# Attention with a quantised product behind it: products with v for two key tiles at a time, in every second slot

### What is the reference?

```python
def attn(x, wq, bq, wk, bk, wv, bv, wo, bo):
    q, k, v = (split_heads(x @ w + b) for w, b in ((wq, bq), (wk, bk), (wv, bv)))
    q, k = rope(q, k)
    a = softmax(einsum('bhqd,bhkd->bhqk', q, k) * 16 ** -0.5, axis=-1)
    y = einsum('bhqk,bhkd->bhqd', a, v)
    return merge_heads(y) @ wo + bo

def ffn(x, rhs):                       # int8 product
    s, r = absmax(x, axis=2) / 127, absmax(rhs, axis=0) / 127
    return (round(x / s) @ round(rhs / r)) * s * r

x = x + attn(layernorm(x), ...)        # x: (16, 512, 256) float32
out = x + ffn(layernorm(x), rhs)
```

### What was edited?

- Products with v: in odd slots only, for two key tiles in a row (eight matmuls), so a quad has two such runs in place of four. The late place for the first tile goes. The first pair of a quad starts in slot 5 behind the quad's first slot, where it was slot 4.
- The copy of y_acc on ScalarE moves from the end of every slot 3 of four to the next slot, behind its first exponential.
- Place C is gone. Units are put anew into A and E of odd and even slots; ScalarE and VectorE evict them at the same places. In an even slot without a unit in A, the second pair of scores stands ahead of the third scoresT matmul (it was every fourth slot).
- The rotation, rounding, gathering and normalising steps move by up to a slot, and bo's sum moves from offset 30 to 32, where k's rotation of a later batch was at offset 31 (-17) and still is.

```diff
-LOAD_X, LN1_STATS, LN1_APPLY = -37, -34, -30
+LOAD_X, LN1_STATS, LN1_APPLY = -37, -33, -30
 ROPE_Q, ROPE_K = -20, -17
-TAKE_PART = ((-17, -14), (-13, -12))
-REST = ((-15, -13), (-12, -12))
-STACK = ((-14, -13), (-12, -11), (-10, -10))
+TAKE_PART = ((-17, -15), (-13, -11))
+REST = ((-15, -13), (-12, -11))
+STACK = ((-15, -14), (-12, -10), (-11, -9))
 ROWMAX = -7
-GATHER, RECIP, PUT, SPREAD = (13, 20), (15, 23), (17, 24), (22, 25)
-SCALE_Y = 28
+GATHER, RECIP, PUT, SPREAD = (14, 21), (16, 24), (18, 25), (23, 26)
+SCALE_Y = 29
-LOAD_RES, ADD_BO = 29, 30
-LN2_REUSE, LN2_FIRST, LN2_SECOND, LN2_APPLY = 33, 34, 35, 36
+LOAD_RES, ADD_BO = 28, 32
+LN2_REUSE, LN2_FIRST, LN2_SECOND, LN2_APPLY = 33, 34, 36, 37
...
-    [("xT", 0, -25, A), ("xT", 1, -25, E)]
-    + [("q", 0, -24, E), ("q", 1, -22, A), ("q", 2, -21, A), ("q", 3, -20, E)]
-    + [("k", n, -19 + n, E) for n in range(4)]
-    + [("v", n, -13 + n, E) for n in range(4)]
+    [("xT", 0, -26, E), ("xT", 1, -25, E)]
+    + [("q", 0, -24, A), ("q", 1, -24, E), ("q", 2, -20, E), ("q", 3, -19, E)]
+    + [("k", 0, -18, A), ("k", 1, -18, E), ("k", 2, -17, E), ("k", 3, -16, A)]
+    + [("v", 0, -12, A), ("v", 1, -12, E), ("v", 2, -11, E), ("v", 3, -10, A)]
     + [("maxT", g, 4 * g - 3, A) for g in range(QUADS)]
-    + [("wo", 0, 33, E), ("wo", 1, 34, A), ("wo", 2, 34, E), ("wo", 3, 35, A)]
+    + [("wo", 0, 33, E), ("wo", 1, 34, A), ("wo", 2, 34, E), ("wo", 3, 35, E)]
...
 def quad_step(slot):
-    g, kt = divmod((slot - 4) % 16, 4)
-    return g, kt, 4 * g + 4 + kt
+    g, pair = divmod((slot - 5) % 16 // 2, 2)
+    return g, 2 * pair, 4 * g + 5 + 2 * pair
...
@@ ScalarE, move_products
-                    b = batch_at(s, 4 * g + 7)
-                    if b is not None and s < END - 1:
+                    b = batch_at(s, 4 * g + 8)
+                    if b is not None:
...
@@ ScalarE, slot
                 exp(s, 0)
-                if s % 4 == 0:
-                    unit(s - 1, E)
+                move_products(s)
                 exp(s, 1)
                 unit(s, A)
                 take_parts(s, 0)
...
-                unit(s, C)
                 take_parts(s, 1)
                 exp(s, 3)
-                if s % 4 == 3:
-                    move_products(s)
-                else:
-                    unit(s, E)
+                unit(s, E)
...
@@ VectorE, slot
                 row_maxima(s, 1)
-                unit(s, C)
+                unit(s, E)
                 ln1_sums_of(s, 1)
-                unit(s, E)
+                quant_scale(batch_at(s, QUANT_MAX))
                 normalise_y(s)
-                quant_scale(batch_at(s, QUANT_MAX))
...
@@ TensorE
-            def products_with_v(s, late):
-                g, kt, offset = quad_step(s)
+            def products_with_v(s):
+                g, first, offset = quad_step(s)
                 b = batch_at(s, offset)
-                if b is None or late != (kt == 0):
+                if b is None or s % 2 == 0:
                     return
-                if kt < 2:
-                    wait(pe, exp_done, 64 * b + 16 * (g + 1) - (TT - 1 if kt == 0 else 0))
-                if kt == 0:
+                if first == 0:
+                    wait(pe, exp_done, 64 * b + 16 * (g + 1))
                     wait(pe, y_moved, 4 * b + g)
-                for j in range(4):
-                    h = 4 * g + j
-                    last = nc.tensor.matmul(y_acc[LANE * j:LANE * j + VW, :], v_ones[:, b % 2, kt, h, :],
-                                            probs[:, h % 8, kt, :], start=(kt == 0), stop=(kt == TT - 1))
-                if kt == TT - 1:
+                for kt in (first, first + 1):
+                    for j in range(4):
+                        h = 4 * g + j
+                        last = nc.tensor.matmul(y_acc[LANE * j:LANE * j + VW, :], v_ones[:, b % 2, kt, h, :],
+                                                probs[:, h % 8, kt, :], start=(kt == 0), stop=(kt == TT - 1))
+                if first == 2:
                     last.then_inc(pv_done, 1)

             def slot(s):
                 transposed_scores(s, 0)
                 row_scores(s, 0)
                 transposed_scores(s, 1)
-                products_with_v(s, False)
+                products_with_v(s)
                 unit(s, A)
-                if s % 4 == 0:
+                if s % 2 == 0 and UNIT_AT.get((s, A)) is None:
                     row_scores(s, 1)
                     transposed_scores(s, 2)
                 else:
                     transposed_scores(s, 2)
                     row_scores(s, 1)
-                products_with_v(s, True)
-                unit(s, C)
                 transposed_scores(s, 3)
                 unit(s, E)
```

More of the change, by code:

```diff
@@ L50 @@
 AHEAD = ("xT", "q", "k", "v")
-A, C, E = range(3)
+A, E = range(2)
 UNITS = (
-    [("xT", 0, -25, A), ("xT", 1, -25, E)]
-    + [("q", 0, -24, E), ("q", 1, -22, A), ("q", 2, -21, A), ("q", 3, -20, E)]
-    + [("k", n, -19 + n, E) for n in range(4)]
-    + [("v", n, -13 + n, E) for n in range(4)]
+    [("xT", 0, -26, E), ("xT", 1, -25, E)]
+    + [("q", 0, -24, A), ("q", 1, -24, E), ("q", 2, -20, E), ("q", 3, -19, E)]
+    + [("k", 0, -18, A), ("k", 1, -18, E), ("k", 2, -17, E), ("k", 3, -16, A)]
+    + [("v", 0, -12, A), ("v", 1, -12, E), ("v", 2, -11, E), ("v", 3, -10, A)]
     + [("maxT", g, 4 * g - 3, A) for g in range(QUADS)]
-    + [("wo", 0, 33, E), ("wo", 1, 34, A), ("wo", 2, 34, E), ("wo", 3, 35, A)]
+    + [("wo", 0, 33, E), ("wo", 1, 34, A), ("wo", 2, 34, E), ("wo", 3, 35, E)]
     + [("xqT", 0, 41, E), ("ffn", 0, 42, E), ("ffn", 1, 43, E)]
 )
-RHS_UNITS = [("rhs", 0, 1, E), ("rhs", 1, 3, A), ("rhs", 2, 9, C)]
+RHS_UNITS = [("rhs", 0, 1, E), ("rhs", 1, 3, E), ("rhs", 2, 9, E)]
 LAST = B - 1
-NEXT_TO_LAST = {SCALE_Y: 26, LOAD_RES: 12, ADD_BO: 15, LN2_REUSE: 27, LN2_FIRST: 28, LN2_SECOND: 29, LN2_APPLY: 30}
+NEXT_TO_LAST = {SCALE_Y: 27, LOAD_RES: 13, ADD_BO: 17, LN2_REUSE: 27, LN2_FIRST: 28, LN2_SECOND: 29, LN2_APPLY: 30}
 NEXT_TO_LAST_WO = [(28, A), (28, E), (29, A), (29, E)]
@@ L978, in _ @@
                     scale_last(0, 0, 0, TT)
-                if s == 16 * LAST + 12:
+                if s == 16 * LAST + 13:
                     invert_last(1, 0, 0, TT)
@@ L1262, in _ @@
                     spread_last(0, 0, 0, TT)
-                if s == 16 * LAST + 12:
+                if s == 16 * LAST + 13:
                     turn_last(1, 0, 0, TT)
-                if s == 16 * LAST + 13:
-                    spread_last(1, 0, 0, TT)
                 if s == 16 * LAST + 14:
                     wo_last(0, 0)
+                    spread_last(1, 0, 0, TT)
             turn_last(2, 0, 0, TT)
```

### What does the profiler show before the change?

The page is one execution under the profiler, slowest core; times in us unless marked ns, Lnnn a source line. Parts: engine busy times, 40 slices in busy tenths (PEclk is TensorE's granted clock), DMA queues, the critical chain, the costliest instruction groups (busy, mean ns, idle before and its releaser), DMA issues.

```text
span 1095.1 us, 16576 instructions
## 1 busy us (share of the span) xinstructions
PE 1044.6 (95%) x5694; PEld 451.7 (41%) x5694; DVE 856.3 (78%) x1204; ACT 753.1 (69%) x1442; POOL 605.9 (55%) x648
## 2 busy tenths in 40 slices
PE   7579999999999999999999999999999999998986
PEld 5233333444444444444444444444444444432333
DVE  6596767788788878878887878788887888788756
ACT  2157777777677777777777777777777777776661
POOL 2271444739285574829567582947658293853141
PEclk9689999999999999999999999999999999999998
DMA  4312042323324243332324322341433233243011
GB/s 140 112 60 77 12 137 60 109 68 107 100 69 124 75 117 62 107 96 82 117 68 131 83 84 86 97 120 51 136 79 98 72 107 88 57 130 89 21 50 39
DMA packets 95078, 96.24 MB, mean 88 GB/s; under 512 B 15251, under 2 KB 90899, under 8 KB 94995
## 3 DMA queue, kind: packets, MB, share of 16 engines
q1 hardware_dynamic: 91682, 92.31, 29.4%
q10 hardware_dynamic: 3312, 2.89, 0.9%
HBM read 27.00 MB, written 8.88 MB: 33 GB/s over the span
## 4 chain that ended last, share of the span: by engine, by line
PE 88%; DVE 5%; DMA 2%; POOL 2%; ACT 1%; issue 1%; SPq 1%; DVEq 0%; POOLq 0%; ACTq 0%
PE y_acc L1197 22%; PE scoresT L1164 20%; PE scores L1179 19%; PE shared L1148 11%; PE shared L1139 10%; PE shared L1109 2%; DVE rowmax L872 1%; PE shared L1105 1%; PE shared L1132 1%; DMA yT<-recips 1%; PE scores L1252 1%; DMA xn<-in_L_attn_x_dram 1%; PE scores L1085 0%; ACT parts L585 0%; POOL xn L470 0%
## 5 line engine op out<-in xcount | busy, mean ns | idle before, releaser
L872 DVE TENSOR_REDUCE rowmax<-scores 128x2 f32<-128x1024 f32 x512 | 616.0, 1218 | 151.4 <-PE scores L1179 149.1
L640 ACT ACTIVATE probs<-scoresT 128x512 f32<-128x512 f32 x1024 | 595.8, 603 | 150.9 <-PE scoresT L1164 135.4
L1164 PE MATMUL scoresT<-q_stack,k_stack 98*128 98x512 bf16 x1024 | 389.3, 383 | 10.2 <-ACT probs L640 5.3
L1179 PE MATMUL scores<-k_stack,q_stack 96*128 96x512 bf16 x1024 | 307.9, 382 | 7.3 <-DVE rowmax L872 7.3
L1197 PE MATMUL y_acc<-probs,v_ones 128*17 128x512 f32 x2016 | 266.1, 600 | 0.0
L1164 PEld LDWEIGHTS scoresT<-q_stack,k_stack 98*128 98x128 bf16 x1024 | 98.4, 97 | 212.7 <-ACT probs L640 141.7
L1179 PEld LDWEIGHTS scores<-k_stack,q_stack 96*128 96x128 bf16 x1024 | 98.8, 99 | 113.2 <-DVE rowmax L872 18.0
L523 POOL TENSOR_TENSOR f<-x,f 128x1024 f32<-128x1024 f32 x14 | 33.4, 2386 | 154.6 <-DVE f L855 154.6
L624 ACT ACTIVATE qk<-shared,bqk 128x256 f32<-128x256 f32 x120 | 57.2, 477 | 76.7 <-PE shared L1139 76.7
L509 POOL TENSOR_SCALAR f<-f,f_inv 128x256 f32<-128x256 f32 x56 | 25.9, 482 | 119.4 <-DVE f_inv L940 119.4
L533 POOL TENSOR_TENSOR parts<-qk,cos_sb 128x512 f32<-128x512 f32 x30 | 50.2, 1673 | 54.5 <-ACT qk L624 54.5
(11 more groups left out here) (161 smaller groups left out, 951.7 us busy)
## 6 DMA issues: line engine op xcount, KB each, us to landing
q_stack<-parts SPq DMA_DIRECT2D x192, 128.0 KB
k_stack<-parts SPq DMA_DIRECT2D x186, 128.0 KB
xn<-in_L_attn_x_dram SPq DMA_DIRECT2D x16, 512.0 KB, 4.1
y_raw<-y_quad SPq DMA_DIRECT2D x120, 64.0 KB
yT<-recips SPq DMA_DIRECT2D x30, 256.0 KB
x<-in_L_attn_x_dram SPq DMA_DIRECT2D x15, 512.0 KB, 4.3
out_dram<-f SPq DMA_DIRECT2D x14, 512.0 KB, 5.2
q_stack<-maxparts SPq DMA_DIRECT2D x128, 4.0 KB, 2.6
```

The source lines that it names most:

```text
L640: nc.scalar.activation(probs[:, h % 8, kt, :], scoresT[kt % 2][:, :], ACT.Exp, scale=SCALE).then_inc(exp_done, 1)
L872: nc.vector.tensor_reduce(rowmax[:, g % 2, col:col + 2], scores[pair][:, :, :], AX.X, ALU.max).then_inc(rowmax_done, 1)
L1164: nc.tensor.matmul(scoresT[kt % 2][:, :], k_stack[:, b % 2, h, kt * P:(kt + 1) * P], q_stack[:, b % 2, h, :], start=True, stop=True).then_ ...
L1179: last = nc.tensor.matmul(scores[pair][:, u, :], q_stack[0:ROWS, b % 2, h, qt * P:(qt + 1) * P], k_stack[0:ROWS, b % 2, h, :], start=True, ...
```

### What were the times without the change?

| | |
|---|---|
| time, median of 3 runs (lowest to highest) | 1095.83 us (1094.44 to 1097.75) |
| profiled execution, own time | 1096.93 us |
| its span in the trace | 1095.1 us |
| TensorE matmul, busy | 1044.6 us (95%) |
| VectorE, busy | 856.3 us (78%) |
| ScalarE, busy | 753.1 us (69%) |
| GpSimd, busy | 605.9 us (55%) |
| mean granted TensorE clock | 0.980 |
| TensorE's share of the chain that ended last | 88% |

### What was expected?

The prediction took TensorE to bound the kernel: 1095.8 us, less 25 for joined runs of products, plus 13 for stalls at y's copy, gives 1084 us, between 1066 and 1103, with a 0.60 chance of faster.

### What happened to the run time?

New time over old: 1.0247, so slower.

| | before | after |
|---|---|---|
| time, median | 1095.13 us (4 runs, 1093.95 to 1097.75) | 1122.21 us (4 runs, 1121.88 to 1122.70) |
| ratio, 95% interval | | 1.0247 (1.0234 to 1.0259) |
| span of the profiled execution | 1095.1 us | 1120.9 us |
| TensorE in the chain that ended last | 88% | 66% (GpSimd 17%, ScalarE 9%) |
| mean granted TensorE clock | 0.980 | 0.965 |

A forecast was written before the change was run, and what follows sets the result against it.

The forecast's parts named there:

- the joined runs: On TensorE, joining two runs of products with v drops eight entries and exits a batch, 1.6 us, about 25 us in all.
- y's copy: On ScalarE behind an even slot's first exponential, it delays the fourth scoresT matmul: 0.4 us for two slots a batch, 13 us.
- only moved: Units in the slots: the change only moves them; the sum gives this no time of its own.
- The way to the other side: All four copies a batch stall TensorE 0.6 us, ScalarE's evictions behind: 38 us against 25 saved, 1109 us; slower given 0.25.

### Why was the prediction wrong?

It forecast 1084 us, faster, within 1066 to 1103; the changed kernel took 1122.21 us, 2.5% slower.

- **The main cause.** The change made two engines wait for GpSimd's queue. It put ScalarE's first rounding of k one slot nearer to k's rotation, and it put bo's sum, which VectorE needs to evict wo's first unit, behind the rotation instead of ahead of it. GpSimd needs 5.08 us from the last eviction of k to the rotation's end, then 2.77 us for bo's sum. TensorE stops three times a batch, in the slot with wo's first unit: 0.85 and 0.18 us for exponentials stuck behind the rounding and 0.72 us for the bank that VectorE can't empty without bo's sum. With both moves undone, and all the rest of the change kept, the kernel took 1080.91 us: the two moves together cost 41.3 us, falls of the clock included.
- **One delay, not two.** With bo's sum alone put back it took 1120.33 us, with the rounding alone 1118.91. Undone singly, each hands its time to the other: the sum ahead lengthens ScalarE's wait from 1.25 to 1.99 us, and the later rounding lets TensorE reach the wait for the sum sooner, 2.09 us where it was 0.72.
- **The step that failed.** The sum had two terms, the joined runs and y's copy, and put all else that the change moves at nothing; of the units it says that they are only moved, and of the rotation, the rounding and bo's sum it says nothing. It looked at the engine that is busy and at the engine that feeds it, and didn't follow the queue of GpSimd, 55% busy, to the place where its results are next needed. Of what it put at nothing, the rounding and bo's sum cost the 41.3 us. The trace of before already had the numbers: the rotation's end 5.09 us behind the start of its third product, and ScalarE's rounding of k waiting 0.27 us for that end, a slot later than the change puts it.
- **The saving came out a little larger than forecast.** The forecast was 0.20 us for each pair of runs joined, 1.6 us a batch, 25 us. Two tiles in one run took 1.84 us, two runs 2 x 0.99 us and a second entry of 0.09: 0.23 us a pair, 1.84 us a batch, an estimated 29 us over 15.75 batches. The Trainium skill (TensorEngine Tiling (Array Packing), "Key Properties") says that a change of tiling mode drains TensorE. The trace agrees in that fewer changes cost less, 0.23 us for each entry and exit left out.
- **The price of the copy was about right.** The forecast was two stops of 0.4 us a batch, 13 us, where ScalarE's copy stands ahead of exponentials. In the kernel with both moves undone a batch has two, 0.37 and 0.31 us of idle, or 0.53 and 0.47 by the distance from start to start; the second has evictions on ScalarE around the copy too. The wait was reckoned at 2.17 us from the first scoresT matmul to the fourth, and 2.05 were measured (483.43 to 485.48). A batch would be 63.06 - 1.84 + 1.00 = 62.22 us by these terms, and 61.90 were measured; where the other 0.3 us went isn't shown. So the forecast of 1084 us is near what the change gives without the two moves, 1080.91.
- **The way to the other side named in the prediction was the wrong one.** It put a slower kernel down to all four copies stalling TensorE, 1109 us. With the copy alone put back to the end of its slot the kernel took 1127.07 us: stops moved to the eviction behind it, 8.6 us of new waits for the shared bank, a batch took 64.76 us where 64.17 stood, and the wait for bo's sum stayed at 9.2 us (9.3 in the changed kernel).
- **The clock added to it.** Five batches of the changed kernel show a fall of the granted clock behind the slot with the three stops (0.53 from 528 to 531 us, 1.00 from 531 on), and a batch takes 65.85 us with one and 64.17 without: about 5 x 1.68 = 8.4 us in all. One more, at 138 us behind a stop of 1.86 us for the rounding, holds the clock at 0.52 for 7 us, an estimated 7 x 0.48 = 3.4 us. With both moves undone neither the slot with wo's first unit nor the place of that stop is followed by one. The stops themselves lengthened each of 13 batches by 64.17 - 61.90 = 2.27 us, 29.5 us in all. Together this makes an estimated 41 us, beside the 41.3 measured. The forecast had no such term.

By batch: 63.06 us before, 61.90 with the change and both moves undone, 64.17 with the change, 65.85 with a fall of the clock in it.

### What carries over to other kernels?

When work on a secondary engine is moved, write down for each of its results when it ends and who stands next in line for it, and look at that slot: an engine that is half idle on average still sets the end of a chain of 5 us and more. Two waits that end in the same queue can hand a delay to each other, as here, where the single undos gave 1.9 and 3.3 us and both together 41.3; so a single undo that changes next to nothing doesn't acquit a cause. A stop of the bounding engine can cost more than its length when the clock falls behind it.

### What did the runs show of the hardware?

- The same stop doesn't always bring the clock down: in the changed kernel 5 of 13 batches with the three stops, 1.75 us of idle in all, were followed by slower matmuls (scoresT 0.63 us where 0.38 is usual), and with the copy put back one of 13, though the three stops were the same length. With the first rounding of k alone put back by a slot, 5 of 13 single stops of about 2.1 us were followed by such a fall. What decides it stays open here.
- The distance between starts shows more loss than the records of idle: 2.23 us by starts in the slot with the three stops, 1.75 us by the records, and 64.17 - 61.90 = 2.27 us by the batches of the kernels with and without the two moves.
